# Last expert layer: TensorE turns a tile before it makes the second product of the tile ahead of it

### What does this kernel compute?

```python
def activation_quant(x):
    scale = 127.0 / jnp.clip(jnp.max(jnp.abs(x), axis=-1, keepdims=True), EPS, None)
    return jnp.clip(jnp.round(x * scale), -128.0, 127.0) / scale

def bitlinear(x, w):
    ...
    return jnp.einsum('bsd,hd->bsh', xq, wq)
h = bitlinear(x, w1)                      # 256 -> 1024
h = jax.nn.gelu(h, approximate=False)
return bitlinear(h, w2)                   # 1024 -> 256
```

### Which lines change?

In each step TensorE issues the turn of tile T before the second product of tile T-1. The turn gets a wait of its own: both copies of the tile before must have left banks 4 and 5. Before, the second product of T-1 waited for these copies and stood ahead of the turn.

```diff
             def tensor_turn(pe, T, k):
                 hold(pe, s.shifted, was.shifted + T + 1)
+                hold(pe, s.wholeT, was.wholeT + T * 2)
                 for c in range(IC):
                     tp = pe.transpose(bank[4 + c // 4][:, c % 4 * P:(c % 4 + 1) * P], shifted[:, k % 2, c * P:(c + 1) * P], ident[:, :])
                 tp.then_inc(s.turned, 1)
...
                         if k + 2 < BT or more:
                             tensor_up(pe, T + 2, k)
+                        tensor_turn(pe, T, k)
                         if k or not isinstance(i, int) or i:
                             tensor_down(pe, T - 1, (k - 1) % BT)
-                        tensor_turn(pe, T, k)
                 over_blocks(pe, step)
                 tensor_down(pe, TILES - 1, BT - 1)
```

### What does the profiler show before the change?

The page is one execution under the profiler, slowest core; times in us unless marked ns, Lnnn a source line. Parts: engine busy times, 40 slices in busy tenths (PEclk is TensorE's granted clock), DMA queues, the critical chain, the costliest instruction groups (busy, mean ns, idle before and its releaser), DMA issues.

```text
span 1099.8 us, 20339 instructions
## 1 busy us (share of the span) xinstructions
PE 900.0 (82%) x5861; PEld 673.8 (61%) x5861; DVE 777.1 (71%) x2020; ACT 607.1 (55%) x1385; POOL 441.5 (40%) x518
## 2 busy tenths in 40 slices
PE   5867969977999875788879899986899999963486
PEld 3556859976777634444456555644778888732354
DVE  6756637967888677888768887755856455389885
ACT  3663337764444258799835556666235655431764
POOL 3175634541000012677435545441037777706000
PEclk9978989997999988999969999999999999965699
DMA  9943546758200011222191002002025533360001
GB/s 267 184 152 118 182 152 213 231 167 284 77 20 6 1 54 48 55 75 75 63 300 31 11 11 67 1 20 87 1 69 177 156 128 98 96 215 0 1 25 53
DMA packets 95971, 109.19 MB, mean 99 GB/s; under 512 B 14269, under 2 KB 85842, under 8 KB 95874
## 3 DMA queue, kind: packets, MB, share of 16 engines
q1 hardware_dynamic: 84162, 76.76, 23.6%
q0 software_dynamic: 11712, 31.20, 8.9%
HBM read 73.89 MB, written 34.03 MB: 98 GB/s over the span
## 4 chain that ended last, share of the span: by engine, by line
PE 45%; DVE 13%; POOL 11%; issue 8%; ACT 7%; DMA 3%; SPq 0%; ACTq 0%; DVEq 0%; POOLq 0%
PE bank L3346 4%; PE bank L2768 3%; PE bank L1584 3%; POOL f_outputs L2095 2%; PE bank L2809 2%; POOL f_got L2087 2%; PE bank L1610 2%; PE bank L3372 2%; POOL f_got L3124 2%; PE bank L2802 2%; POOL f_outputs L3130 2%; PE bank L1903 2%; DVE resid L1000 2%; PE bank L1928 2%; PE bank L3723 1%
## 5 line engine op out<-in xcount | busy, mean ns | idle before, releaser
L3124 POOL DMA_INDIRECT f_got<-f_tokens,f_places x54 | 53.6, 992 | 64.0 <-DVE f_places L946 47.8
L3256 DVE TENSOR_TENSOR f_act<-f_silu,bank 128x256 f32<-128x256 f32 x54 | 22.8, 421 | 63.5 <-ACT f_silu L3173 62.2
L1284 POOL DMA_INDIRECT f_outputs<-f_y,f_places x39 | 41.6, 1066 | 56.6 <-ACT f_y L1334 35.0
L3130 POOL DMA_INDIRECT f_outputs<-f_y,f_places x54 | 54.7, 1014 | 22.9 <-issue 11.6
L2522 POOL TENSOR_TENSOR work<-work 128x512 f32<-128x512 f32 x32 | 32.7, 1053 | 71.1 <-ACT work L2572 71.1
L2087 POOL DMA_INDIRECT f_got<-f_tokens,f_places x39 | 38.1, 976 | 54.6 <-DVE f_places L946 37.7
L2670 DVE TENSOR_REDUCE work<-bank 128x8 f32<-128x512 f32 x64 | 43.4, 678 | 12.4 <-PE bank L2768 12.2
L2095 POOL DMA_INDIRECT f_outputs<-f_y,f_places x39 | 40.5, 1038 | 23.2 <-ACT f_y L2150 15.0
L3173 ACT ACTIVATE f_silu<-bank 128x256 f32<-128x256 f32 x54 | 20.7, 384 | 52.6 <-PE bank L3346 52.6
L2674 DVE TENSOR_TENSOR work<-bank,work 128x512 f32<-128x512 f32 x64 | 44.3, 692 | 3.7 <-ACT work L2634 1.6
L2634 ACT ACTIVATE work<-work 128x512 f32<-128x512 f32 x64 | 40.3, 630 | 7.3 <-DVE work L2674 7.2
(11 more groups left out here) (557 smaller groups left out, 3144.4 us busy)
## 6 DMA issues: line engine op xcount, KB each, us to landing
f_back<-f_outputs SPq DMA_DIRECT2D x21, 256.0 KB, 4.9
f_back<-f_outputs SPq DMA_DIRECT2D x10, 512.0 KB, 6.4
f_got<-f_sorted SPq DMA_DIRECT2D x39, 129.0 KB
f_sorted<-clear_row SPq DMA_DIRECT2D x1, 4992.0 KB, 25.1
raw<-in_L_ffn_w SPq DMA_DIRECT2D x24, 176.0 KB
tern_raw<-in_L_ffn_gate_w SPq DMA_DIRECT2D x8, 512.0 KB, 5.7
tern_raw<-in_L_ffn_up_w SPq DMA_DIRECT2D x8, 512.0 KB, 4.2
tern_raw<-in_L_ffn_down_w SPq DMA_DIRECT2D x8, 512.0 KB, 5.8
```

What stands on the lines that cost most here:

```text
L1284: pool.indirect_dma_start(g.outputs, bass.IndirectOffsetOnAxis(ap=dest[:, j:j + 1], axis=0), y_out[:, j % OUT_RING, :], None).then_inc(gon ...
L3124: pool.indirect_dma_start(got[:, j % GATHERS, :], None, tokens, bass.IndirectOffsetOnAxis(ap=sorter.token[:, j:j + 1], axis=0)).then_inc(s ...
L3130: pool.indirect_dma_start(outputs, bass.IndirectOffsetOnAxis(ap=sorter.dest[:, j:j + 1], axis=0), y_out[:, j % OUT_RING, :], None).then_in ...
```

### What were the times without the change?

| | |
|---|---|
| time, median of 3 runs | 1101.11 us (1100.45 to 1102.65) |
| span of the profiled execution | 1099.8 us |
| busy TensorE | 900.0 us (82%) |
| busy VectorE | 777.1 us (71%) |
| busy ScalarE | 607.1 us (55%) |
| granted clock of TensorE, 1034 to 1090 us | 1.00 |

### Faster or slower?

Run time went down by 0.77%.

The changed kernel takes 1091.79 us (median of 5 runs, 1086.74 to 1094.83), against 1101.11 us before (5 runs). The ratio is 0.9923, with a 95% interval of 0.9895 to 0.9951: faster by about 8.5 us, between 5.4 and 11.6 (the two medians differ by 9.3). The span of the profiled execution is 1089.9 us, against 1099.8 us.

A forecast was written before the change was run, and what follows sets the result against it. The prediction took a TensorE-ScalarE ring, 3.42 us a tile, as the bound. About 5 us from VectorE's pace plus 3.8 us of lag made 8 to 9 us, less 1 us: about 7.7, so 1093.4 us, range 1091.0 to 1097.0.

The forecast's parts named there:

- VectorE's part of the sum: Last layer, from tile 4's maximum: twelve tiles at 2.82 to 2.95 us end the last shift about 5 us earlier.
- The lag of TensorE behind VectorE: Last tile: its turn started 3.8 us behind its shift; with VectorE leading, that lag goes.
- What follows the last turn: End of the last layer's tiles, behind the last turn: stays as it was.
- The allowance of 1 us: Taken off the 8 to 9 us gain for loop branches and imperfect overlap, leaving about 7.7 us.
- The slower way: Turn stuck behind ScalarE also holds second product, delaying VectorE: 0.4 us on each of 15 tiles, 1107 us; slower 0.03.
- The next limits: Tiles after the change: VectorE limits next, 2.82 us, 2.95 allowed in the loop; TensorE's three parts take roughly 2.7 us.

### Why was the prediction right?

The main cause: before the change, TensorE's in-order queue put the second product of tile T-1, which waits for ScalarE's copy, ahead of the turn of tile T. Product, turn, copy and hand-back thus followed one another, 3.42 us a tile, and every engine had a gap in every tile (TensorE mostly 0.65 us, ScalarE 1.1 to 1.3, VectorE 0.3 to 0.5). With the turn first, the copy runs beside the second and the first product, and the tile takes 2.92 us, VectorE's own time. The last layer's tiles, from the start of the first maximum to the end of the last addition (the stage), went from 59.36 to 51.12 us. That the copy was the link is shown from both sides: with the copies cut from 1.08 to 0.66 us the old order fell from 3.42 to 2.96 us a tile, while the new order stayed at 2.92. That VectorE is the new limit is shown the same way: with its maximum cut from 1.2 to 0.7 us the new order fell to 2.68 us a tile, and the old one stayed at 3.42. With the new wait alone, in the old order, the kernel took 1100.89 us, as before, so the order and not the wait made the gain.

**The time.** The forecast was 1093.4 us, a gain of 7.7, in a range of 1091.0 to 1097.0; the measured median was 1091.79 us, and the ratio of the runs gives a gain of 8.5 us.

**VectorE's part of the sum.** The forecast let VectorE, freed of its waits, make the twelve tiles from the fifth maximum on at 2.82 to 2.95 us each and so end its last shift about 5 us earlier. Its own figures give 4.9 to 6.5 us; "about 5" is their low end. From the fifth maximum to the end of the last shift it took 40.28 us before (1088.45 − 1048.17) and 34.39 us with the change (1081.96 − 1047.57), 5.89 us less and within the forecast's 33.8 to 35.4. But 0.96 us was lost ahead of it: from the first to the fifth maximum it took 11.28 us before and 12.24 us with the change, because TensorE ran some of that stretch at a lower clock, which the forecast did not have. So the last shift came 4.93 us earlier, and that it came so near to "about 5" is partly luck.

**The lag of TensorE behind VectorE.** Before, the last turn started 3.80 us after its shift had ended, since TensorE had fallen behind by more than a tile; the forecast let this go whole. It fell to 0.46 us, so 3.34 us came back. The forecast left out the remaining 0.46 us, which the chain of waits shows as the time between the shift's end and the turn's start, nearly all of it without a wait that the profile could name.

**What follows the last turn.** The forecast left it as it was: 4.00 us before, from the turn's start to the end of the last addition, and 4.03 us after. Together 5.89 − 0.96 + 3.34 − 0.03 = 8.24 us.

**The allowance of 1 us.** The forecast took it off for loop branches and imperfect overlap and came to 7.7 us. The loop did not need it: its tiles took 2.92 us, within the 2.95 that the forecast already allowed there. A loss of this size did occur at another place, the 0.96 us of the first four tiles. So the allowance brought the sum near the measured gain partly by chance.

**The slower way.** The forecast named one: the turn, held by ScalarE's queue, holds the second product too, and VectorE's addition comes late, at 1107 us. It did not come about. In the loop VectorE shows no idle time before its maximum, and shortening ScalarE's copies there moved the tile by nothing, so ScalarE held nobody up.

**The next limits.** The forecast put TensorE at roughly 2.7 us a tile; with VectorE relieved the chain ran through TensorE alone in the loop and the tile took 2.68 us. Busy time would have named the wrong engine: in the loop of the changed kernel TensorE is busy 98% and VectorE 92%, yet cutting VectorE's work sped the tile up. The Trainium skill warns of this in Perfetto Trace Analysis, section Identifying the Most-Contended Engine: TensorE's busy share is no good measure of its headroom, and the share of its weight loads, beside its rate of arithmetic, is to be read instead. This case's runs agree: the weight loads fill 16.35 of the loop's 23.36 us, 70%, which is below VectorE's 92%. The same page says in its section Matmuls that independent groups of matmuls should rotate through the banks of PSUM, TensorE's output memory, so that the evacuation of one overlaps the matmuls of the next. Here the turned tile has one pair of banks and no rotation, and the order of issue alone, with the same banks, gave the overlap.

### What carries over to other kernels?

Look at an in-order queue for an instruction that waits for the newest result of another engine and stands ahead of one that doesn't need it: exchanging the two takes the other engine's time off the ring (the steps that each tile has to wait through one after the other) at the price of one explicit wait, as far as the buffers allow. Price such a change by two terms, the pace of the next limit in the loop and the lag that the freed engine had behind its producer when the loop ends; here they were 5.9 and 3.3 us, less 1.0 us that a slower clock took in the first tiles. Find the limit by shortening one engine's work in both orders, for a saving that turns into idle time marks an engine that isn't it.

### What did the runs show of the hardware?

The granted clock of TensorE in the first tiles differed between executions. In the changed kernel the first turn took 1.91 us, against 1.07 us for the second, and the granted clock from 1036 to 1048 us was 0.86. The kernel before had 1.00 in that stretch, and its first turn took 1.04 us. The two first turns, the changed kernel's above:

```profile
1040.24 1.91 PE L3717 MATMUL bank<-ident,work 128*128 128x128 f32 x8
```

```profile
1041.17 1.04 PE L3716 MATMUL bank<-ident,work 128*128 128x128 f32 x8
```

The new order is not enough to set it: the first step has no second product, so up to the end of the first turn TensorE does the same work in both orders, and in the new order with shorter copies the first turn took 1.04 us, after the same kind of pauses ahead of it (TensorE idled 1.94 and 1.27 us there, 1.85 and 1.26 us in the changed kernel). In the new order with the shorter maximum it took 1.91 us again, after 2.01 and 1.27 us, while the kernel before kept the higher clock after 2.02 and 1.27 us. The new wait alone, in the old order, left the first turn at 1.04 us. Two of the seven traces show the slow turn, both of them in the new order, and what decides it stays open. Of the two levels, 1.2 and 2.4 GHz, the slow turn fits the lower. The changed kernel's chain of waits runs there through the slow first product (1.70 us) and the slow turn (1.72 us). This cost about 1.0 us in the first four tiles of the profiled execution, an estimate: from the first to the fifth maximum 12.24 us, against 11.20 us in the new order with shorter copies and 11.28 us in the kernel before. The Trainium skill, in TensorE: Matmul & The Clock Gate, Part 1, says of a kernel's start that the number of slow matmuls varies from run to run of one kernel. Each kernel was profiled only once here, so no run shows that; the traces show the same TensorE instructions at either level in different executions.
